# Attention vectors and b1 as single rows spread by TensorE, low part of W1 on GpSimd, transpositions before the first graph

## The chip, the cores and the metric

The kernel runs on one core of one Trainium2 chip. The metric is the device time of one execution in microseconds, median of several runs. Lower is better.

## The reference, cut to what matters

64 graphs of 128 nodes with 256 features each go through a pre-norm block twice.

```python
h = relu(layernorm(x))                       # x: (64, 128, 256)
x = x + GAT(adj, h)                          # two attention layers
h = relu(layernorm(x))
x = x + h + h @ (W3[0] + W3[1]).T + take(label_bias, adj).sum(2)

# GAT, first layer (4 heads of 128 features), per graph
xl   = (h @ W1).reshape(N, 4, 128)           # W1: (256, 512)
asrc = einsum('nhf,hf->nh', xl, att_src1)    # att_src1, att_dst1: (4, 128)
adst = einsum('nhf,hf->nh', xl, att_dst1)
e    = leaky_relu(asrc[:, None] + adst[None], 0.2), masked by adj or the diagonal
h1   = elu(einsum('sdh,shf->dhf', softmax(e, axis=0), xl) + b1)     # b1: (512,)
# the second layer is the same with one head, W2 (512, 256), att_src2, att_dst2, b2
```

The kernel folds the attention vectors into the weights: W1 times att_src1, summed over the features of a head, gives 4 columns per vector, so the scores come from one product with h. W1 and its folded columns are each held as a high part in the rounded fp32r type and a low part (the rest), because a product in fp32r alone is not exact enough.

## The kernel before, in words

Each of the five engines runs its own list of small stages; a stage is one step for one graph. The function `pipeline` (L54) walks a time step t from the smallest lag to G plus the largest. In each t an engine runs its stages in the written order, each for graph g = t - lag, so a stage with lag -4 works four graphs ahead of one with lag 0. The first steps and the last are written out, the rest is a loop of four graphs per turn. Every engine executes in order; engines meet only through semaphores. The order on each engine is that of the lists at L781 (DVE), L944 (PE), L396 (POOL), L517 (ACT) and L293 (SP).

Weights are loaded once. Their staging areas lie in the upper end of `x_all`, the tile that later holds all of x, and the small helper `stage` hands them out from the top. SP issues x and adj in pairs of graphs and, in one step, W2, att_src2, att_dst2, b2, W3 and two label rows (L265 to L274). The load of graphs 4 and 5 comes behind all of these on the same queue, and waits until the first two graphs have been read. ACT issues W1 (L401), then att_src1 and att_dst1 (L403) and b1 (L404), each of the last three read from HBM 128 times, once into each partition: 256 KB each. All four count on one semaphore, and each user waits for all four.

The work on W1: DVE multiplies W1 by the spread att_src1 (L560), sums (L562), waits for ACT's rounded copy (L509) and subtracts it from W1 to get the low part (L564). POOL multiplies W1 by the spread att_dst1 (L383), and DVE sums that product (L570). Then DVE writes the high and low columns into `w1_att_cols` (L576, L577, L580). These stages have lag -2 (DVE, ACT) and -3 (POOL).

The work on a graph in its first steps: DVE statistics (L636, L655, L656), POOL inverse standard deviation for two graphs (L323, L325), DVE normalises (L682, `hn`), PE transposes it twice (L829, `transpose_h`, into pH), ACT copies with relu (L427, L428), POOL takes the low part (L354, `low_h`), PE computes the score rows (L837, L838; for graph 0 they wait for `w1_att_cols`) and the features (L846 to L848). Then come the score matrix (L855, L858), softmax, and so on.

PSUM tiles in play: pX for the features, pA for the transposed attention and its product, pZ for scores, pY for layer 2, pF for W3 and the last product, pH for transposed h.

Of the kernel before, what the change touches and what calls it, by code (L numbers as in the profile page):

```python
# [5 lines left out]
def gat_graphconv_block(  # L6
# [24 lines left out]
    G, N, D = x.shape  # L31
# [52 lines left out]
    with ExitStack() as ctx:  # L84
# [42 lines left out]
        def stage(*shape):  # L127
            size = 1
            for n in shape:
                size *= n  # L130
            staged[0] -= size
            names = "abc"[:len(shape)]
            return x_all[:, staged[0]:staged[0] + size].rearrange(
                f"p ({' '.join(names)}) -> p {' '.join(names)}", **dict(zip(names, shape)))
# [4 lines left out]
        att1_bc = stage(2, HF)  # L139
# [6 lines left out]
        assert staged[0] >= (AHEAD + 2) * 2 * D  # L146
# [70 lines left out]
            sem(n) for n in ("ident", "consts", "prep", "w3T", "w3ready", "w1ready", "w2ready"))  # L217
        s_w1att, s_w2att, s_w1hi, s_w2hi, s_w2lo = (sem(n) for n in ("w1att", "w2att", "w1hi", "w2hi", "w2lo"))
# [87 lines left out]
        def _(pool):  # L306
# [72 lines left out]
            def weigh_w1(g, p):  # L379
                if not first(g):  # L380
                    return
                pool.wait_ge(s_w1dma, 64)
                pool.tensor_tensor(w1_att[:, 1, :].rearrange("p (k n) -> p k n", k=KD), w1_f[:, :, :],  # L383
                                   att1_bc[:, 1, :].unsqueeze(1).broadcast_to([128, KD, HF]), ALU.mult).then_inc(s_w1att, 1)

            def weigh_w2(g, p):
                if not first(g):
# [9 lines left out]
                            (inverse_std2, 6), (inverse_std1, -3), (weigh_w1, -3)])  # L397

        @block.scalar
        def _(act):  # L400
            act.dma_start(w1_f[:, :, :], W1.rearrange("(k p) n -> p k n", p=128)).then_inc(s_w1dma, 16)  # L401
            for j, a in enumerate((att_src1, att_dst1)):
                act.dma_start(att1_bc[:, j, :], a.rearrange("h f -> (h f)").unsqueeze(0).broadcast_to([128, HF])).then_inc(s_w1dma, 16)  # L403
            act.dma_start(b1_bc[:, :], b1.unsqueeze(0).broadcast_to([128, HF])).then_inc(s_w1dma, 16)  # L404
# [100 lines left out]
            def high_w1(g, p):  # L505
                if not first(g):
                    return
                act.wait_ge(s_w1dma, 64)
                act.activation(w1_hi[:, :, :], w1_f[:, :, :], ACT.Copy).then_inc(s_w1hi, 1)  # L509

# [11 lines left out]
        def _(dve):  # L522
# [9 lines left out]
            dve.memset(w1_att_cols[:, :, :, :].bitcast(F32), 0.0)  # L532
            dve.memset(label_rows[:, :].bitcast(F32), 0.0).then_inc(s_consts, 1)
# [22 lines left out]
            def weigh_w1(g, p):  # L556
                if not first(g):
                    return
                dve.wait_ge(s_w1dma, 64)
                link(dve.tensor_tensor(w1_att[:, 0, :].rearrange("p (k n) -> p k n", k=KD), w1_f[:, :, :],  # L560
                                       att1_bc[:, 0, :].unsqueeze(1).broadcast_to([128, KD, HF]), ALU.mult))
                dve.tensor_reduce(w1_scores[:, 0, :], w1_att[:, 0, :].rearrange("p (m f) -> p m f", f=FH), AX.X, ALU.add)  # L562
                dve.wait_ge(s_w1hi, 1)
                link(dve.tensor_tensor(w1_lo[:, :, :], w1_f[:, :, :], w1_hi[:, :, :].bitcast(F32), ALU.subtract))  # L564

            def prepare_w1(g, p):
                if not first(g):
                    return
                dve.wait_ge(s_w1att, 1)
                link(dve.tensor_reduce(w1_scores[:, 1, :], w1_att[:, 1, :].rearrange("p (m f) -> p m f", f=FH), AX.X, ALU.add))  # L570
# [238 lines left out]
        def _(pe):  # L809
            pe.wait_ge(s_consts, 2)  # L810

# [29 lines left out]
            def project1(g, p):  # L841
                pe.wait_ge(s_hTlo, g + 1)
# [125 lines left out]
```

## Time and profile before

| | us |
|---|---|
| median of 3 runs | 532.21 (531.6 to 533.09) |
| profiled execution | 532.61 |
| its span, first to last instruction | 530.9 |
| PE busy | 492.1 (93%) |
| DVE busy | 492.0 (93%) |
| ACT busy | 419.5 (79%) |
| POOL busy | 402.1 (76%) |

The profile has a page (shares, 40 slices, the chain that ended last, the costliest groups) and views that can be asked for a stretch: instructions in order of time, busy time by stretch, DMA issues with their time to landing. An engine busy 93% of the whole can still stand idle in the first stretch, so the page is read first for the steady part, and the timeline for the start. The page's slices of 13.3 us show PE at 0, 4 and 7 tenths in the first three and at 9 from the sixth slice until the 38th.

### The profile page before, as it was taken

The page shows a single profiled execution, that of the slowest core. Times are in us where ns is not written, and L with a number is a line of the kernel's source. Part 1 is how long each engine was busy: PE and PEld are TensorE (multiplying, and loading weights), DVE is VectorE, ACT ScalarE, POOL GpSimd, SP SyncE. Part 2 cuts the span into 40 slices and gives each one's busy share as a digit, 9 for nine tenths or more (in the row PEclk, how much of TensorE's full clock was granted, in tenths as well). Part 3 has the DMA queues.
Part 4 walks back from the last instruction along what each step waited for, and adds up shares of the span by engine and source line. Part 5 has one row for each costly group of instructions (what it writes and reads, how often), then busy time and mean ns, then how long its engine had stood idle before and what let it go on. Part 6 is the DMA issues. An engine that isn't in the chain of part 4 may idle for free.

```text
span 530.9 us, 14794 instructions
## 1 busy us (share of the span) xinstructions
PE 492.1 (93%) x3398; PEld 424.0 (80%) x3398; DVE 492.0 (93%) x1495; ACT 419.5 (79%) x1603; POOL 402.1 (76%) x557
## 2 busy tenths in 40 slices
PE   0478899999999999999999999999999999999875
PEld 0356788888898888888898888888898888888653
DVE  6978999999999999999999999999999999999862
ACT  3167798987898888888898888988889888888741
POOL 3837698887787888778787887878787888887542
PEclk9969999999999999999999999999999999999995
DMA  8301111111111111110111111111111110001001
GB/s 236 91 31 34 31 33 32 53 54 31 43 50 51 51 44 38 51 51 28 43 50 51 51 49 32 50 51 37 35 50 51 51 51 2 21 23 42 22 22 41
DMA packets 29893, 24.62 MB, mean 46 GB/s; under 512 B 2085, under 2 KB 29225, under 8 KB 29866
## 3 DMA queue, kind: packets, MB, share of 16 engines
q1 hardware_dynamic: 29154, 23.01, 14.2%
q10 hardware_dynamic: 712, 1.32, 0.9%
q8 instruction: 9, 0.15, 0.1%
q14 instruction: 18, 0.15, 0.1%
HBM read 15.34 MB, written 8.39 MB: 45 GB/s over the span
## 4 chain that ended last, share of the span: by engine, by line
DVE 43%; issue 27%; PE 14%; POOL 6%; ACT 3%; DVEq 3%; DMA 2%; SPq 1%; ACTq 0%; POOLq 0%
DVE L L705 5%; DVE h L724 5%; DVE nmax L710 3%; DVE bn L769 3%; DVE elu_e L718 3%; DVE xl L701 3%; DVE x_all L779 2%; DVE hn L682 2%; DMA x_all<-in_x 2%; DVE h2n L689 2%; DVE L L745 2%; DVE top_label L662 1%; DVE bn L636 1%; PE pA L873 1%; DVE ab L730 1%
## 5 line engine op out<-in xcount | busy, mean ns | idle before, releaser
L331 POOL TENSOR_TENSOR h_lo<-h,h_hi 128x512 fp32r<-128x512 f32 x64 | 81.7, 1276 | 36.7 <-ACT h_hi L497 36.7
L445 ACT ACTIVATE L<-L,nmax 128x128 f32<-128x128 f32 x256 | 100.5, 418 | 0.3 <-DVE nmax L710 0.3
L497 ACT ACTIVATE h_hi<-h 128x512 fp32r<-128x512 f32 x64 | 40.5, 633 | 52.2 <-DVE h L724 52.1
L347 POOL TENSOR_TENSOR P<-L,rsum 128x512 f32<-128x512 f32 x64 | 71.2, 1113 | 13.4 <-DVE rsum L714 13.1
L354 POOL TENSOR_TENSOR hT_lo<-hT_f,hT_hi 128x256 fp32r<-128x256 f32 x64 | 48.4, 756 | 41.5 <-ACT hT_hi L428 41.5
L885 PE MATMUL pY<-w_hi,h_hi 128*128 128x258 f32 x256 | 78.0, 305 | 0.6 <-ACT xl L503 0.6
L887 PE MATMUL pY<-w_hi,h_lo 128*128 128x258 f32 x256 | 72.6, 283 | 0.0
L886 PE MATMUL pY<-w_lo,h_hi 128*128 128x258 f32 x256 | 72.5, 283 | 0.0
L873 PEld LDWEIGHTS pA<-PT,xl 128*128 128x128 f32 x512 | 66.9, 191 | 4.8 <-ACT PT L453 1.3
L873 PE MATMUL pA<-PT,xl 128*128 128x128 f32 x512 | 67.6, 275 | 0.5 <-ACT PT L453 0.5
L445 ACT ACTIVATION_READ_ACCUMULATOR L<-L,nmax 128x1 f32 x256 | 55.5, 217 | 0.0
L718 DVE TENSOR_SCALAR elu_e<-elu_e 128x512 f32<-128x512 f32 x64 | 53.9, 843 | 0.9 <-ACT elu_e L459 0.9
L846 PE MATMUL pX<-w_hi,hT_hi 128*128 128x512 f32 x128 | 52.8, 413 | 0.7 <-DVE xl L701 0.7
L377 POOL TENSOR_TENSOR x_all<-x_all,b_bc 128x256 f32 (+1 forms) x64 | 53.4, 835 | 0.0
L361 POOL TENSOR_TENSOR h2T_lo<-h2T_f,h2T_hi 128x256 fp32r<-128x256 f32 x64 | 47.0, 734 | 7.8 <-ACT h2T_hi L491 7.7
L848 PE MATMUL pX<-w_hi,hT_lo 128*128 128x512 f32 x128 | 51.8, 405 | 0.0
L847 PE MATMUL pX<-w_lo,hT_hi 128*128 128x512 f32 x128 | 51.8, 404 | 0.0
L885 PEld LDWEIGHTS pY<-w_hi,h_hi 128*128 128x128 f32 x256 | 48.7, 190 | 1.2 <-POOL h_lo L331 1.0
L886 PEld LDWEIGHTS pY<-w_lo,h_hi 128*128 128x128 f32 x256 | 48.8, 191 | 0.0
L887 PEld LDWEIGHTS pY<-w_hi,h_lo 128*128 128x128 f32 x256 | 48.7, 190 | 0.0
L724 DVE TENSOR_TENSOR h<-pA,elu_e 128x512 f32<-128x512 f32 x64 | 44.3, 692 | 1.9
L705 DVE TENSOR_TENSOR L<-pZ,L 128x512 f32<-128x512 f32 x64 | 43.6, 681 | 0.3 <-ACT L L440 0.3
(138 smaller groups left out, 1739.9 us busy)
## 6 DMA issues: line engine op xcount, KB each, us to landing
x_all<-in_x SPq DMA_DIRECT2D x32, 256.0 KB, 2.8
out<-x_all SPq DMA_DIRECT2D x32, 256.0 KB, 2.2
adj_all<-in_adj SPq DMA_DIRECT2D x32, 128.0 KB, 2.6
rhs<-lhs SPq DMA_DIRECT2D x128, 4.0 KB
rhs<-lhs SPq DMA_DIRECT2D x64, 1.0 KB
x_all<-in_L_gnn_W ACTq DMA_DIRECT2D x1, 512.0 KB, 5.0
x_all<-in_L_gnn_W SPq DMA_DIRECT2D x1, 512.0 KB, 8.5
x_all<-in_L_gnn_weights SPq DMA_DIRECT2D x2, 256.0 KB, 9.7
```

The lines of the kernel that those rows point to most:

```text
L331: pool.tensor_tensor(h1_lo[p][:, :, :].rearrange("p a b -> p (a b)"), h1[p][:, :], h1_hi[p][:, :, :].rearrange("p a b -> p (a b)").bitcast ...
L347: pool.tensor_tensor(P1[p][:, :, :], L1[p][:, :, :], rsum1[p][:, :].unsqueeze(2).broadcast_to([128, H, 128]), ALU.mult).then_inc(s_P1, 1)
L377: pool.tensor_tensor(of_graph(x_all, g, D), of_graph(x_all, g, D), b2_bc[:, :], ALU.add).then_inc(s_xb, 1)
L445: last = act.activation(L1[p][:, h, :], L1[p][:, h, :], ACT.Exp, bias=nmax1[p][:, h:h + 1], accum_out=sum1[p][:, h:h + 1])
L705: dve.tensor_tensor(L1[p][:, :, :].rearrange("p h s -> p (h s)"), pZ[:, :], L1[p][:, :, :].rearrange("p h s -> p (h s)"), ALU.max).then_in ...
L718: dve.tensor_scalar(elu_e[p][:, :], elu_e[p][:, :], 1.0, -1.0, ALU.min, ALU.add).then_inc(s_elu_a, 1)
L724: dve.tensor_tensor(h1[p][:, :], pA[:, :], elu_e[p][:, :], ALU.max).then_inc(s_h1, 1)
L846: pe.matmul(pX[:, :], hT_hi[p][:, k, :], w1_hi[:, k, :], start=(k == 0), stop=False)
L873: mm = pe.matmul(pA[:, h * 128:(h + 1) * 128], xl[p][:, h * FH:(h + 1) * FH], PT1[p][:, h, :], start=True, stop=True)
L885: pe.matmul(pY[:, 0:C2], h1_hi[p][:, k, :], w2_hi[:, k, :], start=(k == 0), stop=False)
L886: pe.matmul(pY[:, 0:C2], h1_hi[p][:, k, :], w2_lo[:, k, :], start=False, stop=False)
L887: mm = pe.matmul(pY[:, 0:C2], h1_lo[p][:, k, :], w2_hi[:, k, :], start=False, stop=(k == KH - 1))
```

## The change

Three rows of 2 KB (att_src1, att_dst1, b1) are loaded into one partition, ahead of W1 on ACT's queue. PE spreads each over the 128 partitions by a product with a row of ones, into pA, pZ and pY, three products of 512 columns in fp32. DVE does both multiplications of W1, with the PSUM tile as operand, and both sums. The low part of W1 goes to POOL. ACT copies b1 from pY. After the three products PE does 24 transpositions of the identity into pF, whose results nobody reads, and only then enters its list of stages. The staging area is 640 elements larger.

```diff
@@ -136,14 +136,15 @@
         w1_f = stage(KD, HF)
         w2_f = stage(KH, D)
         w3_f = stage(2, KD * D).rearrange("p j (k i) -> p j k i", k=KD)
-        att1_bc = stage(2, HF)
+        rows_in = stage(3, HF)[0:1]
+        one_row = stage(1, 128)[0:1, 0, :]
         att2_bc = stage(2, D)
         w1_att = stage(2, KD * HF)
         w2_att = stage(2, KH * D)
         lab = stage(2, D)[0:1]
         lab_f = stage(2, D)[0:1]
         lab_parts = stage(4, D)[0:1].bitcast(F32R)
-        assert staged[0] >= (AHEAD + 2) * 2 * D
+        assert staged[0] >= (AHEAD + 1) * 2 * D
         w1_scores = sb("w1_scores", [128, 2, KD * H])
         w2_scores = sb("w2_scores", [128, 2, KH])
 
@@ -215,6 +216,7 @@
         s_w1dma, s_w2dma, s_w3dma, s_labdma, s_labrow = (sem(n) for n in ("w1dma", "w2dma", "w3dma", "labdma", "labrow"))
         s_ident, s_consts, s_prep, s_w3T, s_w3ready, s_w1ready, s_w2ready = (
             sem(n) for n in ("ident", "consts", "prep", "w3T", "w3ready", "w1ready", "w2ready"))
+        s_rowsdma, s_spread, s_b1 = sem("rowsdma"), sem("rows_spread"), sem("b1_known")
         s_w1att, s_w2att, s_w1hi, s_w2hi, s_w2lo = (sem(n) for n in ("w1att", "w2att", "w1hi", "w2hi", "w2lo"))
         s_bn1, s_mv1, s_rs1a, s_rs1, s_hn = (sem(n) for n in ("bn1_done", "mv1_done", "rs1a", "rs1", "hn_done"))
         s_n0, s_mask, s_xb = sem("n0_done"), sem("mask_done"), sem("x_biased")
@@ -376,12 +378,11 @@
                 pool.wait_ge(s_hn, g + 1)
                 pool.tensor_tensor(of_graph(x_all, g, D), of_graph(x_all, g, D), b2_bc[:, :], ALU.add).then_inc(s_xb, 1)
 
-            def weigh_w1(g, p):
-                if not first(g):
-                    return
-                pool.wait_ge(s_w1dma, 64)
-                pool.tensor_tensor(w1_att[:, 1, :].rearrange("p (k n) -> p k n", k=KD), w1_f[:, :, :],
-                                   att1_bc[:, 1, :].unsqueeze(1).broadcast_to([128, KD, HF]), ALU.mult).then_inc(s_w1att, 1)
+            def low_w1(g, p):
+                if not first(g):
+                    return
+                pool.wait_ge(s_w1hi, 1)
+                pool.tensor_tensor(w1_lo[:, :, :], w1_f[:, :, :], w1_hi[:, :, :].bitcast(F32), ALU.subtract).then_inc(s_w1att, 1)
 
             def weigh_w2(g, p):
                 if not first(g):
@@ -394,14 +395,14 @@
                                    ALU.subtract).then_inc(s_w2lo, 1)
 
             pipeline(pool, [(normalise1, 2), (add_bias2, 0), (mask_off_diagonal, -1), (weigh_w2, 0), (split_h1, 3), (low_h2, 7), (low_h, -1),
-                            (inverse_std2, 6), (inverse_std1, -3), (weigh_w1, -3)])
+                            (inverse_std2, 6), (inverse_std1, -3), (low_w1, -3)])
 
         @block.scalar
         def _(act):
+            for j, a in enumerate((att_src1, att_dst1)):
+                act.dma_start(rows_in[:, j, :], a.rearrange("h f -> (h f)").unsqueeze(0)).then_inc(s_rowsdma, 16)
+            act.dma_start(rows_in[:, 2, :], b1.unsqueeze(0)).then_inc(s_rowsdma, 16)
             act.dma_start(w1_f[:, :, :], W1.rearrange("(k p) n -> p k n", p=128)).then_inc(s_w1dma, 16)
-            for j, a in enumerate((att_src1, att_dst1)):
-                act.dma_start(att1_bc[:, j, :], a.rearrange("h f -> (h f)").unsqueeze(0).broadcast_to([128, HF])).then_inc(s_w1dma, 16)
-            act.dma_start(b1_bc[:, :], b1.unsqueeze(0).broadcast_to([128, HF])).then_inc(s_w1dma, 16)
 
             def place_label_rows(g, p):
                 if not first(g):
@@ -505,8 +506,10 @@
             def high_w1(g, p):
                 if not first(g):
                     return
-                act.wait_ge(s_w1dma, 64)
+                act.wait_ge(s_w1dma, 16)
                 act.activation(w1_hi[:, :, :], w1_f[:, :, :], ACT.Copy).then_inc(s_w1hi, 1)
+                act.wait_ge(s_spread, 3)
+                act.activation(b1_bc[:, :], pY[:, :], ACT.Copy).then_inc(s_b1, 1)
 
             def high_w2(g, p):
                 if not first(g):
@@ -530,6 +533,7 @@
             for p in range(2):
                 dve.memset(ab2[p][:, :].bitcast(F32), 0.0)
             dve.memset(w1_att_cols[:, :, :, :].bitcast(F32), 0.0)
+            dve.memset(one_row[:, :], 1.0)
             dve.memset(label_rows[:, :].bitcast(F32), 0.0).then_inc(s_consts, 1)
 
             dve.wait_ge(s_ident, 6)
@@ -556,18 +560,19 @@
             def weigh_w1(g, p):
                 if not first(g):
                     return
-                dve.wait_ge(s_w1dma, 64)
-                link(dve.tensor_tensor(w1_att[:, 0, :].rearrange("p (k n) -> p k n", k=KD), w1_f[:, :, :],
-                                       att1_bc[:, 0, :].unsqueeze(1).broadcast_to([128, KD, HF]), ALU.mult))
-                dve.tensor_reduce(w1_scores[:, 0, :], w1_att[:, 0, :].rearrange("p (m f) -> p m f", f=FH), AX.X, ALU.add)
-                dve.wait_ge(s_w1hi, 1)
-                link(dve.tensor_tensor(w1_lo[:, :, :], w1_f[:, :, :], w1_hi[:, :, :].bitcast(F32), ALU.subtract))
+                dve.wait_ge(s_w1dma, 16)
+                for j, spread in enumerate((pA, pZ)):
+                    dve.wait_ge(s_spread, j + 1)
+                    link(dve.tensor_tensor(w1_att[:, j, :].rearrange("p (k n) -> p k n", k=KD), w1_f[:, :, :],
+                                           spread[:, :].unsqueeze(1).broadcast_to([128, KD, HF]), ALU.mult))
+                    last = dve.tensor_reduce(w1_scores[:, j, :], w1_att[:, j, :].rearrange("p (m f) -> p m f", f=FH),
+                                             AX.X, ALU.add)
+                link(last)
 
             def prepare_w1(g, p):
                 if not first(g):
                     return
-                dve.wait_ge(s_w1att, 1)
-                link(dve.tensor_reduce(w1_scores[:, 1, :], w1_att[:, 1, :].rearrange("p (m f) -> p m f", f=FH), AX.X, ALU.add))
+                dve.wait_ge(s_b1, 1)
                 cols = w1_scores[:, :, :].rearrange("p j (k h) -> p k j h", k=KD)
                 high, low, high_too = (
                     w1_att_cols[:, :, i, 0:ROWS1].rearrange("p k (j part h) -> p k j part h", j=2, part=2)[:, :, :, part, :]
@@ -807,7 +812,14 @@
 
         @block.tensor
         def _(pe):
+
+            pe.wait_ge(s_consts, 1)
+            pe.wait_ge(s_rowsdma, 48)
+            for j, spread in enumerate((pA, pZ, pY)):
+                pe.matmul(spread[:, :], one_row[:, :], rows_in[:, j, :], start=True, stop=True).then_inc(s_spread, 1)
             pe.wait_ge(s_consts, 2)
+            for _ in range(24):
+                pe.transpose(pF[:, 0:128], ident[:, :], ident[:, :])
 
             def transpose_w3(g, p):
                 if not first(g):
@@ -839,6 +851,8 @@
                 mm.then_inc(s_R1, 1)
 
             def project1(g, p):
+                if first(g):
+                    pe.wait_ge(s_w1att, 1)
                 pe.wait_ge(s_hTlo, g + 1)
                 if after(g, 1):
                     pe.wait_ge(s_xlsb, g)
```

## Rows read from the trace of the kernel before

**Rows 1.** Busy time by stretch: us, then each engine with instructions, granted clock, DMA.
```profile
8.00:10.00 2.00, 0.00 (x0) 0.00 (x0) 0.61 (x2) 0.00 (x0) 0.00 (x0) 1.00 1.05 365
...
22.00:24.00 2.00, 0.50 (x1) 0.19 (x1) 2.00 (x4) 0.00 (x0) 2.00 (x2) 1.00 0.01 2
...
300.00:308.00 8.00, 8.00 (x61) 7.18 (x60) 7.90 (x24) 7.28 (x30) 6.59 (x10) 1.00 0.10 34
```

**Rows 2.** One line over the whole span, DVE's last step of each graph.
```profile
L779 DVE TENSOR_TENSOR x_all<-pF,x_all x64: 415/415/425, 77.0 to 527.8; 128x256 f32 x44, 128x256 f32<-128x256 f32 x20
```

**Rows 3.** DMA issues of the first 30 us: size, us from issue to landing.
```profile
x_all<-in_L_gnn_W ACTq DMA_DIRECT2D x1, 512.0 KB, 5.0
...
b_bc<-in_L_gnn_b ACTq DMA_DIRECT2D x1, 256.0 KB, 7.6
```

**Rows 4.** What the DMA engines moved from 0 to 10 us, with the mean rate.
```profile
DMA packets 2103, 2.42 MB, mean 242 GB/s; under 512 B 129, under 2 KB 1463, under 8 KB 2103
```

**Rows 5.** Timeline, 0 to 18 us: start, us, engine, line, operation, idle before.
```profile
1.38 0.48 ACTq L403 DMA_DIRECT2D x_all<-in_L_gnn_att_src  x1
...
6.92 0.72 POOL L325 TENSOR_TENSOR rstd<-ve,minus_half 128x2 f32<-128x2 f32 x1
...
9.39 0.43 DVE L636 BATCH_NORM_STATS2 bn<-x_all 128x6 f32<-128x256 f32 x1 [2.96 <-DMA x_all<-in_x]
...
10.05 3.43 POOL L383 TENSOR_TENSOR x_all<-x_all 128x1024 f32<-128x1024 f32 x1 [2.41 <-DMA b_bc<-in_L_gnn_b]
10.05 1.22 DVE L560 TENSOR_TENSOR x_all<-x_all 128x1024 f32<-128x1024 f32 x1
...
12.44 2.12 DVE L564 TENSOR_TENSOR w_lo<-x_all,w_hi 128x1024 fp32r<-128x1024 f32 x1
...
16.57 0.48 PE L837 MATMUL pH<-hT_hi,w_att_cols 128*128 128x128 f32 x1 [5.63 <-DVE w_att_cols L580]
...
17.31 0.15 DVE L656 BATCH_NORM_AGGREGATE mv<-bn 128x2 f32<-128x6 f32 x1
...
17.60 0.19 POOL L323 TENSOR_TENSOR ve<-mv,eps_col 128x2 f32<-128x2 f32 x1 [1.83 <-DVE mv L656]
```

**Rows 6.** Chain that ended last, its piece for the load of graphs 4 and 5.
```profile
7.48 9.52 DMA x_all<-in_x
```

**Rows 7.** Timeline, 18 to 31 us, while PE is at the lower rate.
```profile
18.02 0.63 PE L847 MATMUL pX<-w_lo,hT_hi 128*128 128x512 f32 x1
...
18.44 0.63 PE L848 MATMUL pX<-w_hi,hT_lo 128*128 128x512 f32 x1
...
22.41 2.22 POOL L393 TENSOR_TENSOR w_lo<-x_all,w_hi 128x1024 fp32r<-128x1024 f32 x1
...
22.85 0.67 DVE L701 TENSOR_TENSOR xl<-pX,b_bc 128x512 f32<-128x512 f32 x1
23.10 0.19 PEld L858 LDWEIGHTS pZ<-rhs,lhs 128*128 128x128 f32 x1 [2.10 <-DMA rhs<-lhs]
...
28.94 0.63 PE L829 MATMUL pH<-ident,hn 128*128 128x128 f32 x2
...
29.36 0.63 PE L855 MATMUL pZ<-ident_bf,mask_all 128*128 128x512 bf16 x1
...
30.34 0.73 POOL L354 TENSOR_TENSOR hT_lo<-hT_f,hT_hi 128x256 fp32r<-128x256 f32 x1 [3.72 <-ACT hT_hi L428]
```

**Rows 8.** Timeline of PE, 41 to 44 us, at the higher rate.
```profile
41.22 0.60 PE L866 MATMUL pA<-ident,P 128*128 128x128 f32 x4
41.66 0.38 PE L829 MATMUL pH<-ident,hn 128*128 128x128 f32 x2
...
43.08 1.05 PE L873 MATMUL pA<-PT,xl 128*128 128x128 f32 x8
43.89 0.37 PE L885 MATMUL pY<-w_hi,h_hi 128*128 128x258 f32 x1
```

**Rows 9.** Busy time by stretch, where the granted clock is 0.50.
```profile
24.80:34.80 10.00, 8.74 (x25) 6.54 (x26) 7.12 (x18) 4.26 (x18) 5.31 (x8) 0.50 0.12 41
```

## The prediction
> **What bounds the kernel now.** I read the busy time by stretch first. In the middle, PE is busy 8.00 of 8.00 us and DVE 7.90 [rows 1]: nothing in the change touches an instruction there, so the steady part stays. Its length comes from DVE's last step of a graph, which starts at 77.0 for graph 0 and at 527.8 for graph 63 [rows 2]: 450.8 / 63 = 7.16 us per graph. The end is therefore fixed by when the pipeline is filled, and only the start can pay. The same view shows the start: from 8 to 10 us PE and POOL do nothing, DVE 0.61 us, and the DMA engines are full, with 365 GB/s [rows 1].
>
> The timeline of the start then gives the chain. DVE waits for x of graph 2 until 9.39; W1 itself landed at 0.83 + 5.0 = 5.8, but the 256 KB copies of b1, issued at 2.37, landed 7.6 later, at 10.0 [rows 3], and all work on W1 starts at 10.05 [rows 5]. DVE works on W1 without a gap until 16.5; PE's first score product starts at 16.57, and POOL's inverse deviation of graphs 2 and 3 at 17.60, released by DVE's L656 at 17.31 [rows 5]. From there POOL works without a gap, 2.00 of 2.00 us from 22 to 24 [rows 1], on W2 and then on graph 1. So two arrivals count: DVE at L656 (17.31) and POOL at L323 (17.60).
>
> **The loads.** Three copies of 256 KB go, 0.77 MB. The DMA engines ran at 365 GB/s when full [rows 1]: 0.77 / 0.365 = 2.1 us less of traffic, all of it ahead of the load of graphs 4 and 5, which landed at 7.48 + 9.52 = 17.0 [rows 6]; I expect 14.9. The bounds are 0 (the queues take turns, and SP's alone sets its pace) and 3.2 us (at the mean of 242 GB/s over the first 10 us [rows 4]). The price: W1 is issued fourth instead of first, three issues of about 0.5 us later (L403) [rows 5], so at 2.3. W1's 5.0 us to landing hold while x travels beside it: it lands at 7.3, and every user waits for W1 alone, 2.7 us before 10.0. x of graph 2 has lost the ACT queue as a competitor in the first 1.5 us and from 7.3 on: I put it at 7.5 instead of 9.39 (bounds 6 and 9.4). Its normalisation also needs POOL's L325, which ends at 7.64 [rows 5]. So hn of graph 0 ends near 8.2, and DVE is free for W1.
>
> **DVE's work on W1.** Before, from its start at 10.05 to the end of L656 at 17.46: 7.41 us, for a multiplication, the low part, two sums, the columns, and the statistics and normalisation behind them [rows 5]. The low part, 2.12 beside POOL's work, goes to POOL. A second multiplication comes in: 1.22 as L560 [rows 5]; both now read a PSUM operand, and 512 columns from PSUM cost 0.67 (L701) [rows 7], so 1024 at most 1.34. I take 1.22, with 1.34 as the other end. 7.41 - 2.12 + 1.22 = 6.5, and 8.2 + 6.5 = 14.7; with 0.1 for the added links 14.8. That is 2.65 earlier than 17.46. The new wait for b1 in front of the columns is met: the third product is out by 9.4 at the latest (below), and ACT's copy is one instruction. It has no cover but needs none.
>
> **POOL.** It loses L383 (3.43) and gains a subtraction of the kind of L393, 2.22 [rows 7]. It starts when ACT has rounded W1 (7.3 and about the 1.22 that DVE takes for this size, so 8.5, or a little later behind ACT's mask of graph 2, whose load also lands earlier) and ends by 11.5, with a mask step behind it by 13. Bounds: 2.22, and 3.43, the most that this size took beside DVE; both end before its next job can begin. Its new reader, project1 of graph 0, starts after 13 in any case. Cost nothing; that cover is worth 1 us.
>
> **PE, the new thing in its order.** PE enters its list only after 3 products and 24 transpositions, so everything of graph 0 is queued behind these. Rows land at the issue plus about 2 us (a small transfer released PE 2.10 us after it went idle, L858 [rows 7]): third issue over at 2.3, landed at 4.5; bounds 3.5, and 10.0, when the slowest transfer of this queue landed. A product in fp32: four of 128 columns take 43.89 - 43.08 = 0.81 at the granted clock 1.00 [rows 8], so one of 512 columns 0.81, and twice that, 1.62, at 0.50. The contraction over one partition I price the same. A transposition: (41.66 - 41.22) / 4 = 0.11 at the full clock, (29.36 - 28.94) / 2 = 0.21 at 0.50 [rows 7, 8]. At the start the column says 1.00, but two products of 512 columns start 0.42 apart at 18 us [rows 7], which is 1.2 GHz, so PE really starts at the lower level. Products cold: 4.5 + 4.9 = 9.4 (needed by DVE at 8.2 for the first, out at 6.1, and at 10.6 for the second, out at 7.7). The transpositions: 24 x 0.11 = 2.6 if the clock has come up, so until 12.0; 24 x 0.21 = 5.1 if not, so until 14.5. From the start of transpose_h to the end of POOL's low part is 31.07 - 28.94 = 2.13 [rows 7]: the low part of graph 0 ends at 14.1 or at 16.6. POOL runs it ahead of L323. With 14.1 POOL is free before DVE delivers at 14.8, with 16.6 it is not. I take the warm case: PE has been busy for 5 us by then, and before the change it worked on from 16.57, and by 41 to 44 us, after a stretch of dense work, the products run at the full rate [rows 5, 8].
>
> **Sum.** L323 starts at 14.95 instead of 17.60: 2.65 us. The load of graphs 4 and 5, at 14.9, is just met by DVE's next step, so I take 0.15 off: 2.5. From there all is the same chain, shifted. 532.61 - 2.5 = 530.1 for an execution like the profiled one; that one was 0.4 above the median of the runs, so 529.7 as a median.
>
> **A rule that speaks against it.** The row first: between 24.8 and 34.8 the granted clock is 0.50 although PE is busy 8.74 of 10 us [rows 9], so a busy row alone does not guarantee the level of 2.4 GHz. The Trainium skill, "TensorE: Matmul & The Clock Gate", Part 4 (PE-mode transpose), says that transpositions do not count as activity for the clock in the way matmuls do, so a warm-up by transpositions would warm nothing. No row of this trace isolates transpositions, so it can neither confirm nor deny it. By that rule the sum becomes the cold one, the second rival below.
>
> **The rivals.**
> (a) Warmer PE later, 0.15. If the early activity shifts the low-clock stretch, part of 24.8 to 34.8 runs at the full rate. PE's 8.74 us there would be 4.4 [rows 9]; DVE, busy 7.12 of 10, idles 2.9 us in it and could gain no more. I give 2 us on top of 2.5: 527.7. Against: PE is busy only 0.50 of 2.00 us from 22 to 24, while POOL prepares W2 [rows 1], and the clock fell behind just this gap; it stays.
> (b) Cold transpositions, 0.2. PE is the last: low part of graph 0 ends at 16.6, L323 starts at 16.7 instead of 17.60, gain 0.9 at best and 0.4 if the rows land half a microsecond later: 531.5 as a median. It needs the clock down throughout.
> (c) Slower, 0.1. The rows, queued beside x, land late and the clock stays down. PE's extra 10.0 us cold (4.9 + 5.1) in front of transpose_h decide from the point where they end after 17.60 - 2.13 = 15.5, so from rows landing at 5.5. W1, on the same queue, landed at 5.8. At 7.5 they end at 17.5, the low part at 19.6, L323 starts 2.1 late: 534.3. Against: the rows are first in their queue and small.
> (d) The gain at L323 is not passed on, 0.05: some fixed load (W3, labels) sets DVE's waits after 26 us: 532.2. These loads land earlier too.
> The change does what it says in every case; all three parts are in the instruction lists.
>
> **How the numbers follow.** The likeliest, 2 to 3 us gained, has 0.5, (a) 0.15, (b) 0.2, (c) 0.1, (d) 0.05. No change is a difference within 0.3%, 1.6 us, which is about what this kernel's runs can tell. Faster by more: 0.5 and (a), with a little of (b), 0.67. Within: most of (b), (d), 0.22. Slower: (c) and a remainder, 0.11. The time is that of the likeliest, 529.7. The range goes from 527.2, into (a), to 532.2, which takes in (b) and (d) and leaves (c) out. The likeliest alone has 528.9 to 530.6.
>
> **What would show it.** Right: W1's multiplication near 8.2 on DVE, reading PSUM; first score product near 14; L323 near 15; load of graphs 4 and 5 landed near 15; DVE's last step of graph 0 at 74.5, and the same 7.16 us per graph. The transpositions' spacing tells the clock: 0.11 or 0.21. Wrong: PE's last transposition after 13, or a first row product after 5.5, or a first step L779 that has not moved although L323 has.

## The result, and the profile after

| | before | changed |
|---|---|---|
| median of 20 runs, us | 532.99 (530.18 to 534.58) | 531.17 (528.35 to 532.37) |
| profiled execution, us | 532.61 | 531.80 |
| its span, us | 530.9 | 530.1 |

The ratio of the changed kernel to the kernel before is 0.996 (95% interval 0.9946 to 0.9974), 2.1 us less; the medians in the table differ by 1.8. In a second comparison (e11) it was 0.9951 (0.9935 to 0.9966), 2.6 us less. The forecast was 2.5 us less, 529.7. The measured 531.17 lies inside its range of 527.2 to 532.2, but 1.5 us above the forecast: the gain is a little smaller, and the kernel before stands at 532.99 over 20 runs and not at the 532.21 of three runs from which the forecast was counted. The two profiled executions lie only 0.8 us apart: the one of before was faster than its median, the one of after slower.

First the steady part, DVE's last step of a graph (now L784), which answers to [rows 2]:

```profile
L784 DVE TENSOR_TENSOR x_all<-pF,x_all x64: 410/414/425, 76.7 to 527.1; 128x256 f32 x44, 128x256 f32<-128x256 f32 x20
```

(527.1 - 76.7) / 63 = 7.15 us per graph, against 7.16 before. What changed lies in front of 76.7. Here is the start, cut from the timeline of PE, of DVE and of POOL in that order (start, us, engine, line, operation, idle before). It answers to [rows 5]; L661, L325 and L356 are the old L656, L323 and L354.

```profile
4.09 2.04 PE L819 MATMUL pA<-x_all 1*128 1x512 f32 x2 [4.09 <-DMA x_all<-in_L_gnn_b]
...
9.47 5.23 PE L822 MATMUL pF<-ident 128*128 128x128 f32 x24
...
14.54 0.38 PE L841 MATMUL pH<-ident,hn 128*128 128x128 f32 x2
...
17.23 0.30 PE L849 MATMUL pH<-hT_hi,w_att_cols 128*128 128x128 f32 x1 [2.31 <-POOL hT_lo L356]
...
7.71 0.43 DVE L641 BATCH_NORM_STATS2 bn<-x_all 128x6 f32<-128x256 f32 x1 [1.29 <-DMA x_all<-in_x]
8.05 0.40 DVE L687 TENSOR_SCALAR hn<-x_all,mv,rstd 128x256 f32<-128x256 f32 x1
8.37 1.21 DVE L566 TENSOR_TENSOR x_all<-x_all,pA 128x1024 f32<-128x1024 f32 x1
...
10.75 1.21 DVE L566 TENSOR_TENSOR x_all<-x_all,pZ 128x1024 f32<-128x1024 f32 x1
...
14.71 0.15 DVE L661 BATCH_NORM_AGGREGATE mv<-bn 128x2 f32<-128x6 f32 x1
...
15.30 1.21 DVE L592 TENSOR_TENSOR x_all<-x_all 128x1024 f32<-128x1024 f32 x1
...
9.67 2.36 POOL L385 TENSOR_TENSOR w_lo<-x_all,w_hi 128x1024 fp32r<-128x1024 f32 x1 [2.04 <-ACT w_hi L510]
...
15.69 1.40 POOL L356 TENSOR_TENSOR hT_lo<-hT_f,hT_hi 128x256 fp32r<-128x256 f32 x1 [3.03 <-ACT hT_hi L429]
17.05 0.19 POOL L325 TENSOR_TENSOR ve<-mv,eps_col 128x2 f32<-128x2 f32 x1
```

DVE is where the forecast had it: on W1 at 8.37 instead of 10.05, through with L661 at 14.86 instead of 17.46. But POOL's L325 does not follow at 15; it starts at 17.05, 0.55 earlier than before. POOL runs L356, the low part of graph 0, ahead of it, and that waited for PE: the 24 transpositions ran from 9.47 to 14.54, 0.21 each, the price of the lower clock [rows 7]. L356 then took 1.40 instead of 0.73, beside DVE's L592.

Then the stretch behind the start, by stretch (us, the engines, granted clock, DMA), against [rows 9]:

```profile
31.50:34.90 3.40, 1.41 (x11) 1.13 (x11) 3.33 (x8) 1.15 (x3) 1.43 (x2) 1.00 0.01 2
34.90:38.30 3.40, 2.97 (x14) 2.72 (x13) 3.30 (x11) 3.13 (x13) 0.79 (x1) 0.50 0.01 2
38.30:41.70 3.40, 3.40 (x13) 2.75 (x12) 3.37 (x8) 1.05 (x2) 2.90 (x4) 0.50 0.33 87
```

The kernel before stood at 1.00 from 34.9 on. In the changed one PE waits 1.99 us, until 34.20, for DVE, which is held up by its work on the label rows, and then runs at 0.50 until 41.7. (Its record is also at 0.50 from 17.8 to 21.3 and from 24.7 to 28.1; that of the kernel before only from 24.6 to 34.9.) The timeline shows both sides of that stretch, PE first, POOL's low parts of graphs 3 and 4 below:

```profile
38.05 0.63 PE L861 MATMUL pX<-w_lo,hT_hi 128*128 128x512 f32 x1
38.48 0.63 PE L862 MATMUL pX<-w_hi,hT_lo 128*128 128x512 f32 x1
...
33.25 0.79 POOL L356 TENSOR_TENSOR hT_lo<-hT_f,hT_hi 128x256 fp32r<-128x256 f32 x1 [1.11 <-ACT hT_hi L429]
...
43.57 0.74 POOL L356 TENSOR_TENSOR hT_lo<-hT_f,hT_hi 128x256 fp32r<-128x256 f32 x1 [2.37 <-ACT hT_hi L429]
```

Products of 512 columns start 0.43 apart, and graph 4's low part comes 10.3 us behind graph 3's. The table below collects such starts from the timelines of all profiled executions; the last column is the granted clock in the records between the low parts of graphs 3 and 4.

| start, us | inverse deviation of graphs 2, 3 | low part, graph 1 | graph 3 | graph 4 | last step of graph 0 | clock, graph 3 to 4 |
|---|---|---|---|---|---|---|
| before | 17.60 | 24.59 | 36.64 | 44.62 | 77.01 | full |
| changed | 17.05 | 23.28 | 33.25 | 43.57 | 76.69 | low 34.9 to 41.7 |
| changed, again (e11) | 17.67 | 23.88 | 33.83 | 44.14 | 77.24 | low 35.5 to 42.4 |
| no idle transpositions (e1) | 15.44 | 22.43 | 34.53 | 41.99 | 75.09 | full |
| 48 of them (e2) | 19.19 | 25.40 | 35.90 | 44.53 | 77.63 | full |
| low part on DVE (e3) | 16.80 | 23.79 | 34.29 | 44.61 | 77.71 | low 36.5 to 43.3 |
| 20 behind transpose_h (e5) | 15.09 | 22.13 | 32.64 | 42.96 | 76.08 | low 34.9 to 41.8 |
| gaps of graph 0 filled (e8) | 14.83 | 21.74 | 30.59 | 39.47 | 72.58 | low 31.8 to 35.2 |
| and graph 3's (e10) | 14.76 | 21.75 | 30.61 | 39.21 | 72.30 | full |
| idle transpositions alone (e4) | 19.22 | 26.21 | 36.72 | 47.51 | 79.90 | low 38.4 to 45.3 |
| W2 later (e6) | 14.86 | 20.16 | 31.38 | 42.89 | 75.98 | low 32.4 to 35.8 |
| no copies (e7) | 18.47 | 25.46 | 35.98 | 47.12 | 80.21 | low 37.6 to 44.4 |
| no copies, POOL waits (e9) | 16.88 | 23.87 | 34.38 | 43.86 | 76.95 | full |
| before, POOL waits (e12) | 17.82 | 24.81 | 35.33 | 46.13 | 78.51 | low 36.8 to 43.7 |

From graph 3 to graph 4 it takes 7.5 to 9.5 us in the five executions whose clock is full throughout, and 10.3 to 11.1 in the seven where it is low for nearly 7 us of it. The two with half of that took 8.9 (e8) and 11.5 (e6, which has other work there). The best pairs for the clock's price are e2 against e3 and e5: from graph 2 to graph 3 all three take 4.75, and then 8.6 at the full clock and 10.3 at the low one, 1.7 us. The lead of the changed kernel, 3.4 us at graph 3, shrank to 1.05 at graph 4, but that is more than the clock's price: the kernel before had paid for its own low stretch ahead of graph 3, where it took 6.3 us from graph 2 on and the changed one 4.75. From graph 2 to graph 4 it took 14.3 us, the changed kernel 15.1.

Another 0.7 us goes between graph 4 and the last step of graph 0. That takes 33.1 us in all eleven executions without the three copies and 32.4 in the three that have them (before, e4, e12). The clock is full in this stretch in all fourteen, so it isn't the clock. Nearly all of it falls on one step of DVE, first the kernel before, then the changed one:

```profile
68.41 0.42 DVE L718 TENSOR_SCALAR elu_e<-elu_e 128x512 f32<-128x512 f32 x1
68.27 1.46 POOL L347 TENSOR_TENSOR P<-L,rsum 128x512 f32<-128x512 f32 x1 [0.35 <-DVE rsum L714]
...
67.38 1.26 DVE L723 TENSOR_SCALAR elu_e<-elu_e 128x512 f32<-128x512 f32 x1
67.24 1.12 POOL L349 TENSOR_TENSOR P<-L,rsum 128x512 f32<-128x512 f32 x1 [0.38 <-DVE rsum L719]
```

The same two instructions meet at the same distance; with the copies POOL's takes longer, and without them DVE's, 1.26 or 1.27 in all eleven. Why that turns over is not shown.

### The profile page after: what moved, and what is told of

Same layout as the page of the kernel before. It is cut to its first block, busy times and chain, and to the rows that moved or that the text cites. A ratio compares the mean times of both kernels' runs of the same rounds, so it can differ in the third digit from the quotient of the medians.

```text
span 530.1 us, 14858 instructions
## 1 busy us (share of the span) xinstructions
PE 501.4 (95%) x3428; PEld 431.2 (81%) x3428; DVE 493.1 (93%) x1496; ACT 419.8 (79%) x1604; POOL 397.6 (75%) x557
## 3 DMA queue, kind: packets, MB, share of 16 engines
q1 hardware_dynamic: 29154, 23.01, 14.3%
## 4 chain that ended last, share of the span: by engine, by line
PE 66%; DVE 11%; issue 10%; POOL 7%; ACT 3%; DMA 1%; POOLq 0%; ACTq 0%; DVEq 0%; SPq 0%
PE pA L887 8%; PE pC L927 5%; PE pY L901 4%; PE pY L899 4%; PE pX L860 4%; PE pY L900 4%; PE pX L862 4%; PE pX L861 4%; PE pA L880 4%; PE pH L841 3%; PE pF L946 3%; PE pF L947 2%; PE pF L948 2%; PE pH L935 2%; PE pZ L872 2%
## 5 line engine op out<-in xcount | busy, mean ns | idle before, releaser
L356 POOL TENSOR_TENSOR hT_lo<-hT_f,hT_hi 128x256 fp32r<-128x256 f32 x64 | 48.0, 750 | 45.8 <-ACT hT_hi L429 45.8
L349 POOL TENSOR_TENSOR P<-L,rsum 128x512 f32<-128x512 f32 x64 | 69.1, 1080 | 15.6 <-DVE rsum L719 15.2
L729 DVE TENSOR_TENSOR h<-pA,elu_e 128x512 f32<-128x512 f32 x64 | 44.2, 691 | 1.9
L706 DVE TENSOR_TENSOR xl<-pX,b_bc 128x512 f32<-128x512 f32 x64 | 43.1, 673 | 1.9 <-PE pA L887 1.7
```

The lines of the kernel that those rows point to most:

```text
L349: pool.tensor_tensor(P1[p][:, :, :], L1[p][:, :, :], rsum1[p][:, :].unsqueeze(2).broadcast_to([128, H, 128]), ALU.mult).then_inc(s_P1, 1)
```

## The experiments

Each edit is against the changed kernel unless it says otherwise. Each ratio is to the kernel before, run beside it on the same chip. Differences between two experiments are differences of such ratios, and where their intervals overlap they are not resolved.

**e1, no idle transpositions.**

```diff
-            for _ in range(24):
-                pe.transpose(pF[:, 0:128], ident[:, :], ident[:, :])
```

> The changed kernel without the 24 transpositions. Theory A (in the changed kernel PE's own list, not DVE, is late at the start: the transpositions ran at the lower clock from 9.47 to 14.70, and POOL's low part of graph 0 ended only at 17.05): the first transposition of h starts near 9.6, the low part of graph 0 ends near 12.7, POOL's inverse deviation of graphs 2 and 3 starts at 15.0 instead of 17.05, and the time is 1.5 to 2 us under the changed kernel, 529.3. Rival B (the transpositions pay by a warmer clock in the first 42 us): the start is as early as in A, but PE is at the lower level in more of the stretch to 42 us, and the time is no better than the changed kernel's or worse, 531 to 532.5.

529.9 us, ratio 0.9945 (0.9929 to 0.996). The timeline, PE then POOL:

```profile
9.68 0.69 PE L839 MATMUL pH<-ident,hn 128*128 128x128 f32 x2
14.41 0.48 PE L847 MATMUL pH<-hT_hi,w_att_cols 128*128 128x128 f32 x1 [4.04 <-DVE w_att_cols L585]
...
13.04 0.73 POOL L356 TENSOR_TENSOR hT_lo<-hT_f,hT_hi 128x256 fp32r<-128x256 f32 x1
...
15.44 0.19 POOL L325 TENSOR_TENSOR ve<-mv,eps_col 128x2 f32<-128x2 f32 x1 [1.66 <-DVE mv L661]
```

Now L325 waits for DVE's `mv` and not behind L356: the chain of the forecast. It comes 1.6 us before that of the changed kernel. The whole time fell less: the interval overlaps that of the changed kernel in both of its comparisons. The order on PE is shown as the cause of the late L325. That the transpositions cost time overall is not resolved; no gain from them is seen.

**e2, 48 of them.**

```diff
-            for _ in range(24):
+            for _ in range(48):
```

> The changed kernel with 48 transpositions instead of 24. Theory A: they delay everything of graph 0. If transpositions lift the clock, as the record of the changed kernel suggests (it stood at the lower level until 14.4 and at the full one behind the 24), the second half takes 24 x 0.11 = 2.6 us, the low part of graph 0 ends 2.6 us later and the time is 2 to 2.6 us over the changed kernel, 533.5. If they do not lift it, the second half takes 5.2 us and the time is 5 us over, 536. Rival B: the warmer start gives this back, and the time is within 0.7 us of the changed kernel.

531.87 us, ratio 0.9981 (0.996 to 1.0002), about 1 us more than the changed kernel; 2 to 2.6 were expected.

```profile
9.62 7.90 PE L822 MATMUL pF<-ident 128*128 128x128 f32 x48
17.36 0.38 PE L841 MATMUL pH<-ident,hn 128*128 128x128 f32 x2
```

48 at 0.21 would be 10.1 us; they took 7.7, and the first entry in the record of the clock, 1.00, is at 14.7, in their midst. Part of the delay came back: the clock was full from there to 24.9 and between graphs 3 and 4.

**e4, the transpositions alone, in the kernel before.**

```diff
             pe.wait_ge(s_consts, 2)
+            for _ in range(24):
+                pe.transpose(pF[:, 0:128], ident[:, :], ident[:, :])
```

> The kernel before with nothing changed but the 24 transpositions ahead of PE's list. They start at 5.4 and end at 10.6 at the lower clock, where the first transposition of h started at 10.28. Theory A: a delay of 0.3 us at most, hidden behind the wait for the columns of W1 at 16.57: time as before, 533.0, within 0.7. Rival B (the transpositions pay by the clock): 1 to 2 us faster than before, with the granted clock at the full level for more of the first 42 us.

532.97 us, ratio 1.0004 (0.9985 to 1.0022): no gain by themselves. PE's timeline tells about the clock, DVE's and POOL's (below it) about something else.

```profile
5.42 5.38 PE L812 MATMUL pF<-ident 128*128 128x128 f32 x24 [5.42 <-DVE ident_bf L554]
12.24 0.44 PE L831 MATMUL pH<-ident,hn 128*128 128x128 f32 x2 [1.44 <-DVE hn L682]
...
9.74 2.44 DVE L682 TENSOR_SCALAR hn<-x_all,mv,rstd 128x256 f32<-128x256 f32 x1
12.10 1.69 DVE L560 TENSOR_TENSOR x_all<-x_all 128x1024 f32<-128x1024 f32 x1
...
9.68 2.35 POOL L383 TENSOR_TENSOR x_all<-x_all 128x1024 f32<-128x1024 f32 x1 [2.05 <-DMA b_bc<-in_L_gnn_b]
```

PE had done nothing but transpositions when the first entry of the record, 1.00, came at 11.1, and the next pair of transpositions took 0.44 instead of the 0.69 of e1. POOL's L383 began 0.06 us ahead of DVE's L682, and L682 ran as long as L383, 2.44 instead of 0.40 [rows 5]. That put L323 at 19.22, 1.6 us later than before, so this profile can't price the transpositions; the runs do. The same happens to a later normalisation in most executions, 2.35 us in the changed kernel (18.92, beside POOL's L391) and 1.77 before.

**e3, the low part back on DVE.**

```diff
+                dve.wait_ge(s_w1hi, 1)
+                dve.tensor_tensor(w1_lo[:, :, :], w1_f[:, :, :], w1_hi[:, :, :].bitcast(F32), ALU.subtract).then_inc(s_w1att, 1)
```

(ahead of `prepare_w1` on DVE; POOL's own is gone)

> The changed kernel with the low part of W1 taken by DVE behind its two sums, and not by POOL. Theory A (PE's transpositions are last): DVE's statistics of graphs 2 and 3 end 1.2 us later, at 16.1, still before POOL's low part of graph 0 ends at 17.05, so the time stays within 0.5 us of the changed kernel, 531.2. Rival C (DVE's work on W1 sets the start, as the prediction had it): 1.2 to 2.1 us slower, 532.4 to 533.3.

532.17 us, ratio 0.9982 (0.9967 to 0.9996), 1.2 us over the changed kernel's first comparison. Theory A missed. In this execution the first entry of the clock's record, 1.00, is at 12.6, within the transpositions:

```profile
9.60 4.27 PE L823 MATMUL pF<-ident 128*128 128x128 f32 x24
13.71 0.38 PE L842 MATMUL pH<-ident,hn 128*128 128x128 f32 x2
...
14.86 0.76 POOL L356 TENSOR_TENSOR hT_lo<-hT_f,hT_hi 128x256 fp32r<-128x256 f32 x1 [6.59 <-ACT hT_hi L428]
16.80 0.19 POOL L325 TENSOR_TENSOR ve<-mv,eps_col 128x2 f32<-128x2 f32 x1 [1.19 <-DVE mv L662]
```

POOL is through with graph 0 at 15.6 and waits 1.19 us for DVE. PE and DVE are near each other here, and which one is last depends on where the clock rises; with the low part on DVE and an early rise it is DVE. L325 is still 0.25 earlier than in the changed kernel, so the profile doesn't price the move of the low part. The ratios put it at 1.2 us (intervals overlapping) and, against the second comparison, at 1.6 (intervals just apart, on two chips): likely a part of the gain.

**e5, the transpositions behind the first transposition of h.**

```diff
                 mm.then_inc(s_T0, 1)
+                if first(g):
+                    for _ in range(20):
+                        pe.transpose(pF[:, 0:128], ident[:, :], ident[:, :])
```

(in `transpose_h`; those ahead of PE's list are gone)

> The changed kernel with its idle transpositions, now 20, behind the first transposition of h instead of ahead of it, in the time in which PE waits for the columns of W1. Theory A (the place of the transpositions, not their number, is what costs): the start is that of the kernel without them (POOL's low part of graph 0 ends near 13.8, its inverse deviation of graphs 2 and 3 starts near 15.2), and the score products of graph 0 run at the full clock: time as without them or up to 0.7 us less, 529.2 to 529.9. Rival B (a warm clock before graph 0 is worth 1 us or more wherever it comes from): 528.5 or less.

529.25 us, ratio 0.9932 (0.9906 to 0.9958), L325 at 15.09. The lowest ratio of all, with an interval that overlaps e1's and the changed kernel's.

**e8 and e10, the gaps filled too.** e8 is e5 with 7 more in `scores1` of graph 0, ahead of the wait for the spread rows, and 8 more behind its score matrix. e10 adds 9 behind the transposition of graph 3:

```diff
+                if isinstance(g, int) and g == 3:
+                    for _ in range(9):
+                        pe.transpose(pF[:, 0:128], ident[:, :], ident[:, :])
```

> As the kernel with 20 transpositions behind the first transposition of h, and 7 more in graph 0's wait for the spread rows and 8 more behind its score matrix, in the two gaps in which PE waited from 19.2 to 23.2. Theory A with the clock (what the clock costs is paid between 23 and 42 us, and only activity right ahead of that stretch helps): the granted clock stays at the full level from about 14 to the steady part, graph 1 and 2 run at 0.23 us per 512 columns instead of 0.43, and the time is 1.5 to 2.5 us under the kernel without transpositions, 527.5 to 528.4. Rival (PE's speed in that stretch is hidden behind DVE and ACT): within 0.5 us of it, 529.9.

> As the kernel with idle transpositions in the gaps of graph 0, and 9 more behind the first transposition of graph 3, where PE waited 1.96 us for DVE and the clock fell. If the clock's second low stretch is what takes the gain back in the slower of the runs: the time is 0.5 to 1.5 us under that kernel's 529.5, 528.0 to 529.0, and the runs lie closer together. Rival (the spread between the runs comes from elsewhere, such as DVE and POOL meeting differently): 529.5 with the same spread of over 4 us.

e8: 529.5 us, ratio 0.9935 (0.9907 to 0.9963). e10: 529.51 us, ratio 0.9947 (0.9929 to 0.9965). Both missed as medians: no gain over e5 or e1 is seen. The runs of e10 do lie closer together than those of e8, 2.8 us against 4.5, with only seven and eight runs. As single executions they show what a full clock is worth. Of e10, by line and by stretch:

```profile
L784 DVE TENSOR_TENSOR x_all<-pF,x_all x64: 410/414/426, 72.3 to 523.2; 128x256 f32 x44, 128x256 f32<-128x256 f32 x20
```

```profile
30.00:35.00 5.00, 2.63 (x21) 2.24 (x19) 4.93 (x13) 3.21 (x14) 0.92 (x2) 1.00 0.01 2
35.00:42.00 7.00, 6.51 (x43) 5.53 (x43) 5.90 (x13) 5.12 (x20) 6.15 (x9) 1.00 0.19 58
```

Graph 0 ends 4.4 us before the changed kernel's, and the execution took 528.14; 2.3 of the 4.4 were there at L325. Against e5, which differs only in the transpositions in the gaps, L325 is 0.33 earlier and the last step of graph 0 3.8, so a clock that is never low before 77 us is worth some 3.4 us here (e5's is low for 13.7 us of it). But the seven timed runs of e10 go from 528.14 to 530.95, with mean granted clocks from 0.991 down to 0.980 in nearly the same order, and e8's eight from 527.34 (0.991) to 531.82 (0.977). It may be that the transpositions in the gaps don't hold the clock up in every run. It isn't shown, since the mean is over the whole span, and in the profiles the low time behind 500 us alone ranges from 3.2 us (e2) to 14.5 (e8).

**e6, W2 later.** Without idle transpositions; POOL's W2 work one time step later, DVE's W2 columns two.

```diff
-(weigh_w2, 0), (split_h1, 3)
+(weigh_w2, 1), (split_h1, 3)
...
-(elu_clamp, 2), (prepare_w2, 0)
+(elu_clamp, 2), (prepare_w2, 2)
```

> The changed kernel without idle transpositions, and with POOL's two steps on W2 one time step later (beside 3.7 us in which POOL waits for graph 2) and DVE's writing of the W2 columns two steps later. Theory D (behind the start, POOL's order sets the second graph: from its inverse deviation at 15.4 to the low part of graph 1 at 22.4 lie 4.5 us of W2 work, and PE waits for it): graph 1's score products start near 18.7 instead of 23.2, and the time falls by 2 to 3.5 us against the kernel without transpositions, to 526.5 to 528. Rival (DVE, nearly full from 10 us on, is the bound of the fill, so its work only moves): within 0.7 us of it, 529.9.

531.12 us, ratio 0.9962 (0.9942 to 0.9982), 0.9 us slower than e1 (intervals overlapping), and no 2 to 3.5 faster. Graph 1's low part starts at 20.16 instead of 22.43, graph 3's at 31.38 instead of 34.53, but graph 4's at 42.89 instead of 41.99: DVE's W2 columns now stand from 36.15 to 38.8, in front of graph 1's L729, for which PE waited 2.3 us. The lead was given back where the work was put.

**e7 and e9, the loads alone.** In the kernel before the three copies are left out; DVE writes constants into their tiles, so the layer-1 vectors and b1 are left out of the result. e9 adds one wait:

```diff
                 pool.wait_ge(s_w1dma, 16)
+                pool.wait_ge(s_hn, 1)
```

> The kernel before without the three copies of 256 KB: DVE writes constants into their two tiles, so the attention vectors of layer 1 and b1 are left out of the result; everything else, POOL's multiplication too, stands as before. It prices the loads alone. Theory A (the copies, not the new division of work, made the gain): DVE starts on W1 near 8.0 instead of 10.05, POOL's L383 starts at 7.7, the inverse deviation of graphs 2 and 3 starts near 15.6 instead of 17.60, and the time is 1.8 to 2.2 us under the kernel before, 531.0. Rival C (the gain came from the low part's move to POOL): less than 0.8 us under it.

> As the kernel before without the three copies (constants in their tiles, the vectors and b1 left out of the result), and POOL's multiplication of W1 waits until DVE has normalised graph 0. Theory E (the loads were worth 2 us, but without them POOL's 2.3 us instruction begins just ahead of DVE's normalisation, which then takes 2.42 us instead of 0.40): the normalisation takes 0.4 us, DVE starts on W1 near 9.4 instead of 11.35, POOL's inverse deviation of graphs 2 and 3 starts near 16.5 instead of 18.47, and the time falls 1.5 to 2 us under the kernel without copies, to 532.3. Rival (the two merely coincide, and DVE's slow step has another cause): the normalisation stays above 2 us and the time at 534.15.

e7: 534.15 us, ratio 1.0019 (1.0 to 1.0038), against a forecast of 531.0: the largest miss. Its timeline, DVE then POOL:

```profile
9.01 2.42 DVE L682 TENSOR_SCALAR hn<-x_all,mv,rstd 128x256 f32<-128x256 f32 x1 [0.93 <-POOL rstd L325]
11.35 1.69 DVE L560 TENSOR_TENSOR x_all<-x_all 128x1024 f32<-128x1024 f32 x1
...
8.94 2.34 POOL L384 TENSOR_TENSOR x_all<-x_all 128x1024 f32<-128x1024 f32 x1
```

With the data early, POOL's multiplication starts right behind its own inverse deviation and 0.07 ahead of the normalisation that this released, and DVE stands still for its length. e9, the same lines:

```profile
9.00 0.41 DVE L683 TENSOR_SCALAR hn<-x_all,mv,rstd 128x256 f32<-128x256 f32 x1 [0.93 <-POOL rstd L325]
9.33 1.22 DVE L561 TENSOR_TENSOR x_all<-x_all 128x1024 f32<-128x1024 f32 x1
...
9.59 3.17 POOL L385 TENSOR_TENSOR x_all<-x_all 128x1024 f32<-128x1024 f32 x1 [0.62 <-DVE hn L683]
```

532.63 us, ratio 1.0005 (0.999 to 1.002). In the profiles the wait brought the normalisation back to 0.41 and L323 from 18.47 to 16.88, as expected of theory E. In time it took 1.5 us off e7 by the medians, but these come from two chips; by the ratios it is 0.7, with overlapping intervals. It is still no faster than the kernel before. The constants have a part in that: DVE's first statistics start at 6.63 instead of 5.3 behind them. So has the long `elu_e` step: the lead over the kernel before is 0.76 at graph 4 and 0.06 at the last step of graph 0. So the loads alone are not cleanly priced; L323 at 16.88, 0.7 before [rows 5], plus those 1.3 would be 2.0, an estimate.

**e12, the same wait in the kernel before.**

```diff
                 pool.wait_ge(s_w1dma, 64)
+                pool.wait_ge(s_hn, 1)
```

> The kernel before with one wait more: POOL's multiplication of W1 begins only when DVE has normalised graph 0. Theory E (in part of the runs of the kernel before POOL comes first, and DVE's normalisation then takes 2.44 us and its first step on W1 1.69, as in the profile of the kernel with only the transpositions added): the slow runs vanish, the median falls 0.3 to 1 us under the kernel before, 532.3, and the highest run lies below 533.5. Rival: no change, 532.96.

533.04 us, ratio 1.0007 (0.9995 to 1.0018), highest 534.08. A miss: the meeting of POOL and DVE that e4 shows is not what spreads the runs of the kernel before, or the wait costs as much as it saves.

**e11, the changed kernel again.**

> The changed kernel itself once more, on the chip of this job, as the measure for its variants. Expected 531.2 as before, ratio 0.996. Theory A has its profile lie between the one at hand (POOL's inverse deviation of graphs 2 and 3 at 17.05) and 15.2, depending on where in the 24 transpositions the clock rises.

530.13 us, ratio 0.9951 (0.9935 to 0.9966). Its profile has L325 at 17.67, outside the bracket expected: x of graph 2 landed 0.8 later, and the 24 transpositions were again all at the lower clock.

## Why the prediction was right, point by point

**Bound and place: right.** The steady part is unchanged to 0.01 us per graph (7.15 and 7.16). Over its 63 graphs even that makes 0.4 of the 0.8 us between the two profiled executions, 0.3 lie in front of it.

**Loads: right in size.** x of graph 2 released DVE at 7.7 (forecast 7.5), the rows released PE at 4.09 (4.5), and the load of graphs 4 and 5, issued at 7.28, landed 7.6 later, at 14.9 (14.9). W1, issued at 1.98, landed 5.9 later, at 7.9 (7.3), under the cover of DVE's normalisation.

**DVE: right.** Start on W1 at 8.37 (8.2), end of L661 at 14.86 (14.8); a multiplication from PSUM takes 1.21. The forecast took 2.12 off for the low part, which takes only 1.22 on DVE in e3 (13.51) and e4 (14.96); the other 0.9 was time beside POOL's L383. Both went in the changed kernel, so the difference stood.

**POOL: right in the trace before L325.** The subtraction took 2.36 (2.22), where the multiplication of before took 3.43 beside DVE's [rows 5]. That alone doesn't show an effect of PSUM, since the subtraction had started ahead of DVE's instruction; e4's multiplication, which also came first, took 2.35. DVE shows it: its second multiplication, with one operand in PSUM, started at 10.75, inside POOL's subtraction (9.67 to 12.03), and still took 1.21, while L682 in e4 had to wait. The Trainium skill, "SBUF — State Buffer", section "Who interferes with whom", says that a DVE instruction with at most one SBUF input, outside the modes that use two ports, does not contend with GpSimd; that one with two SBUF inputs contends with a GpSimd instruction that reads SBUF; and that in a two-port mode whoever issues first holds the shared ports for its whole instruction. The traces agree, in L566 (1.21), in L682 (0.40 or 2.44) and in L356 beside L592 (1.40 instead of 0.73 [rows 7]). Which mode L682 uses no trace shows. The forecast had not asked which pairs would meet.

**PE: the step that failed.** "I take the warm case", 2.6 us for the transpositions. In both profiles of the changed kernel they took 5.1 to 5.2 us, cold, and L356 ended at 17.1, not 14.1; the products took 5.4 us, not 4.9. That is the second rival's mechanism, with L325 even later than its 16.7, since L356 met DVE's L592. In e3's execution the clock rose within them and PE was ahead of DVE. So the warm case occurs, but is no rule. Of the signs that the forecast named, PE's last transposition came after 13, the first score product at 17.23 and not near 14, and DVE's last step of graph 0 at 76.7 and not at 74.5: by its own signs the forecast was wrong at this step.

**The rule weighed in the forecast: wrong here.** That transpositions don't count for the clock, which the Trainium skill has in "TensorE: Matmul & The Clock Gate", Part 4, does not hold for the transpositions of this kernel, by e4 (transpositions alone, clock up at 11.1) and e2 (up in the midst of 48). The profile lists them as MATMUL and doesn't show whether they use the mode that the page means. They lift the clock, only too late for the work that waits behind them.

**The sum: right for partly other reasons, and partly by luck.** Of the 2.65 us at L325 the profile shows 0.55. Then other things follow that the forecast treated as a plain shift. 0.8 comes back between L325 and graph 1's low part, since L327 no longer meets DVE's L592 (0.70 instead of 1.51). Another 2.1 come by graph 3, with PE at the full clock around 30 where the kernel before had the low one. Then 2.35 are lost from graph 3 to graph 4, with the low clock from 34.9 on, and 0.7 more until graph 0 ends, in DVE's `elu_e` step. That leaves 0.3 at the last step of graph 0, where 2.5 had been forecast. Rival (a) had the clock's part in the stretch right in kind and saw only its good side. The medians fell by 2.1 and 2.6 us nonetheless. In the 20 runs of the changed kernel the four with a mean granted clock of 0.984 or more are the four fastest, 528.35 to 530.14; all others, at 0.977 to 0.981, took 530.32 to 532.37. In the kernel before there is no such order: of its 29 runs beside e1 to e4 the slowest two, 534.13 and 534.55, have 0.988, and runs at 0.980 start at 532.33. How often the low stretch comes in unprofiled runs is not shown, and so it stays open why the medians gained 2.1 and 2.6 us where the profiles show 0.8.

**What the change is worth in its parts.** Loads and the work put on three engines, without the transpositions, have the whole gain (e1, 0.9945). The move of the low part to POOL likely has 1 us or more of it (e3, not cleanly resolved). The transpositions show none, where they stand (e1) or alone (e4). What the loads have by themselves is open (e7, e9). No variant is shown to beat the changed kernel; e5 has the best median, 529.25.

## What to carry to other kernels

Filler work that is to warm an engine belongs behind the first thing that others wait for, and its price is that of the cold clock (L325 at 17.05 with it in front, at 15.09 with it behind; the gain in time is not resolved). A load that lands earlier also moves which instructions of two engines meet: look at what the waiting engine will start next, and at what runs beside it (POOL's L323 came 1.6 us later in e7 than in e9 by this). And follow a gain made at the start through the fill, stretch by stretch, before counting it.

## What the runs showed of the hardware that was not expected

- The granted clock went low in the midst of the fill, after a wait of PE of 1.99 us; 6.8 us of it cost 1.7 us between two graphs (8.6 in e2, 10.3 in e3 and e5).
- The record of the clock has its first entry at 14.4 in the changed kernel. Ahead of it the stretch view shows 1.00 while PE runs at 1.2 GHz (transpositions 0.21 apart from 9.47 on).
- A DVE normalisation of 0.40 us took 2.42 and 2.44 when POOL's instruction started 0.06 or 0.07 us before it. A step of 0.42 on DVE took 1.26 by a like meeting, with the two starts 0.14 apart either way.
- A row of 2 KB landed about 2.1 us behind its issue beside the loads of x (issued until 1.95, PE released at 4.09). Products with a contraction over one row started 1.7 and 1.8 us apart for 512 columns in fp32 at the lower clock, a little over the 1.62 that the forecast had estimated from full ones.
